# Graph network layers on one core: where, within a block of aggregation matmuls, TensorE does its small side matmuls

**Trace summary.** The page is one execution under the profiler, slowest core; times in us unless marked ns, Lnnn a source line. Parts: engine busy times, 40 slices in busy tenths (PEclk is TensorE's granted clock), DMA queues, the critical chain, the costliest instruction groups (busy, mean ns, idle before and its releaser), DMA issues.

```text
span 2343.9 us, 64465 instructions
## 1 busy us (share of the span) xinstructions
PE 2099.4 (90%) x20992; PEld 1351.1 (58%) x20992; DVE 1957.7 (84%) x5366; ACT 1049.5 (45%) x2463; POOL 725.7 (31%) x757
## 2 busy tenths in 40 slices
PE   7589999999999997799994889999999799999992
PEld 6456666666444444445452357777775377777772
DVE  7699999995898896887888578888885488888885
ACT  0177777774000001000002756666665466666654
POOL 1101111110000000000002067777772267777760
PEclk9769999999999998899997999999999999999995
DMA  3024444436988884677742544333344433333431
GB/s 102 22 97 193 192 192 192 180 168 264 310 267 266 262 274 145 188 247 246 245 138 65 198 112 102 100 100 100 99 101 134 155 93 99 100 101 99 100 81 55
DMA packets 124398, 362.58 MB, mean 155 GB/s; under 512 B 46290, under 2 KB 54204, under 8 KB 122524
## 3 DMA queue, kind: packets, MB, share of 16 engines
q1 hardware_dynamic: 93340, 315.68, 39.9%
q0 software_dynamic: 21104, 43.69, 7.7%
q10 hardware_dynamic: 9872, 2.15, 0.5%
HBM read 251.73 MB, written 109.71 MB: 154 GB/s over the span
## 4 chain that ended last, share of the span: by engine, by line
PE 50%; DVE 27%; issue 16%; DVEq 2%; ACT 2%; DMA 1%; POOL 0%; SPq 0%; ACTq 0%; POOLq 0%
PE pc L1835 19%; DVE kept L1425 8%; PE pb L1846 6%; PE pa L1822 6%; PE pb L1853 4%; PE pa L2056 4%; PE pw L1924 2%; DVE kept L1492 2%; PE pb L1924 2%; DVE kept L1420 2%; PE pa L1996 2%; DVE kept L1550 2%; DVE kept L1504 1%; DVE kept L1556 1%; DVEq L1425 1%
## 5 line engine op out<-in xcount | busy, mean ns | idle before, releaser
L717 POOL DMA_INDIRECT kept<-rel_table,big x640 | 624.9, 976 | 374.7 <-issue 191.4
L2056 PE MATMUL pa<-big,g 128*128 128x448 f16 x2744 | 543.2, 355 | 4.8 <-issue 4.8
L1835 PE MATMUL pc<-dis,hT 128*128 128x448 f16 x2304 | 462.2, 355 | 0.0
L2056 PEld LDWEIGHTS pa<-big,g 128*128 128x128 f16 x2744 | 263.3, 99 | 238.7 <-issue 12.0
L788 ACT ACTIVATE pa<-pa,big 128x128 f32<-128x128 f32 x1024 | 274.6, 356 | 251.2 <-PE pa L1822 240.2
L1835 PEld LDWEIGHTS pc<-dis,hT 128*128 128x128 f16 x2304 | 216.4, 98 | 203.2 <-issue 6.4
L1224 DVE TENSOR_SCALAR dis<-iota,big 128x448 f16<-128x448 f16 x1152 | 323.9, 345 | 0.0
L1425 DVE TENSOR_SCALAR kept<-iota,kept 128x196 f16<-128x196 f16 x1568 | 319.1, 282 | 0.0
L1996 PE MATMUL pa<-big,g 128*128 128x448 f16 x1372 | 315.9, 353 | 0.8 <-POOL big L740 0.8
L1231 DVE TENSOR_TENSOR hT<-pa,hT 128x512 f16<-128x512 f32 x256 | 175.2, 685 | 98.5 <-ACT hT L788 97.7
L788 ACT ACTIVATE big<-pw 128x784 f32 (+2 forms) x245 | 190.6, 778 | 84.7 <-PE pw L2013 40.3
(11 more groups left out here) (293 smaller groups left out, 2636.8 us busy)
## 6 DMA issues: line engine op xcount, KB each, us to landing
big<-a_dram SPq DMA_DIRECT2D x196, 784.0 KB, 4.3
a_dram<-big SPq DMA_DIRECT2D x14, 5488.0 KB, 15.2
big<-list_dram SPq DMA_DIRECT2D x128, 288.0 KB, 3.5
rel_table<-big SPq DMA_DIRECT2D x98, 256.0 KB, 2.0
kept<-rel_table,big POOLq DMA_INDIRECT x640
big<-rec_dram SPq DMA_DIRECT2D x128, 30.5 KB
out<-big SPq DMA_DIRECT2D x6, 448.0 KB
rec_dram<-kept ACTq DMA_DIRECT2D x64, 30.5 KB, 2.9
```

Of the source, the lines that this page charges most:

```text
L717: pool.indirect_dma_start(out=part_rows[:, at.q * OT + t, :], out_offset=None, in_=rel_tables[d], in_offset=bass.IndirectOffsetOnAxis(ap=r ...
L1835: mm = pe.matmul(pc[:, at.s, 0:KEYS], picks_kept[:, at.s, half, t, :], keys_hot[:, at.s, t, :], start=(t == 0 and half == 0), stop=(t == B ...
L2056: mm = pe.matmul(pa[:, s, 0:GB], g16[:, half, h, :], a_blocks[:, s, h, :], start=(h == 0 and half == 0), stop=(h == NODE_TILES - 1 and hal ...
```

**Old kernel.**

| | before |
|---|---|
| time, median of 3 runs | 2344.81 us (2344.32 to 2345.13) |
| profiled execution, time | 2345.68 us |
| its span | 2343.9 us |
| TensorE busy | 2099.4 us (90%) |
| VectorE busy | 1957.7 us (84%) |
| ScalarE busy | 1049.5 us (45%) |
| mean granted TensorE clock | 0.953 of full speed |
| chain that ended last | TensorE 50%, VectorE 27%, issue 16% |
| block matmuls of layers 1 and 2 (L2056) | 2744, 355 ns each |

**Computes.**

```python
def gcn(x, edge_index, W0, W1, W2, b0, b1, b2):
    src, dst, norm = _gcn_norm(edge_index, n)          # dis[src] * dis[dst]
    conv = lambda h, W, b: segment_sum((h @ W)[src] * norm[:, None], dst) + b
    h = relu(conv(x, W0, b0)); h = relu(conv(h, W1, b1)); h = relu(conv(h, W2, b2))
    return log_softmax(h, axis=1)

def rgcn_conv(x, src, dst, edge_type, w, W, root, bias):
    m = sum((edge_type == r)[:, None] * (x[src] @ W[r]) for r in range(4)) * w[:, None]
    return segment_sum(m, dst) + x @ root + bias

x = layernorm(x + gcn(x, ...))
x = layernorm(x + rgcn(x, ...))                        # two rgcn_conv, a relu between
```

**Change tried.** Each side matmul step was issued after a whole piece: steps 1 to 5 after pieces 1 to 5 (counted from 0), that is after source tiles 13, 20, 27, 34 and 41. Now they follow source tiles 4, 14, 24, 34 and 43, within pieces. The semaphore signals that a piece has been used and that a block is summed stay on the same matmuls. In a block with four steps the first four of these places are used. The work of the other engines and its order are unchanged.

```diff
+BESIDE_TILES = (4, 14, 24, 34, 43)
...
                                            start=(h == 0 and half == 0),
                                            stop=(h == NODE_TILES - 1 and half == 1),
                                            skip_group_check=True)
-                    mm.then_inc(piece_used if k < PIECES - 1 else block_summed, 1)
-                    if 1 <= k <= len(steps_of):
-                        (rank_in_part if layer == 1 else sum_slots)(steps_of[k - 1])
+                        if h % PIECE == PIECE - 1:
+                            mm.then_inc(piece_used if k < PIECES - 1 else block_summed, 1)
+                        if h in BESIDE_TILES[0:len(steps_of)]:
+                            (rank_in_part if layer == 1 else sum_slots)(steps_of[BESIDE_TILES.index(h)])
                     if first and s == 0 and k == PIECES // 2:
```

**Predicted.** TensorE was taken as the larger part of the chain of waits, ending on VectorE in layer 1. Terms -8.4, +1.4, +4.8 and +3.4 gave +1.2 us; clock falls of +14 us and one more in layer 1 led to 2361 us, range 2345 to 2370.

**Outcome.** Run time stayed within half a per cent, up by 0.19%.

| | before | after |
|---|---|---|
| time, median of 14 runs each | 2344.89 us (2342.51 to 2346.66) | 2349.54 us (2344.96 to 2352.09) |
| ratio after to before | | 1.0019, 95% interval 1.0011 to 1.0027 |
| span of the profiled execution | 2343.9 us | 2344.6 us |
| mean granted TensorE clock | 0.953 | 0.952 |

The kernel became slower by 4.65 us, 0.2%, where 16 us had been forecast. Behind the small difference stand two larger ones of opposite sign, one in each layer. The profiled execution after took 2346.34 us, so it lies near the fast end of its runs. At the end of layer 2 the two traces stand 4.4 us apart: worked out from the rows at 0.19 us per matmul, the last block matmul started at 1244.8 us before and at 1249.2 us after.

The account below looks back on a forecast made before the run.

Parts of the forecast that it names:

- the slow clock behind layer 2's new waits: Layer 2's later blocks: new 2.7 us waits drop the clock in some two blocks of three, 8 or 9 times 1.7, +14 us.
- Layer 1's gain: Ends of twelve layer-1 blocks: two tiles (0.77 us) leave each, counted as 0.7, so -8.4 us.
- Layer 1's first block with side steps: Layer 1's four-step block: first step waits with nine tiles fewer done, about 1.4 us lost, plus one 1.7 us clock fall.
- Layer 2's first block with side steps: Layer 2's first block, waiting 13.49 us for placed edges: 18 more matmuls left behind that wait, +3.4 us.
- Layer 2's later blocks: Twelve layer-2 blocks: a new 2.7 us wait against lost 0.59 us waits, 23.8 us against 23.4, +4.8 us together.

**Why the prediction had the direction but not the size.**

The main cause of the 4.65 us is layer 2, where the first side matmul step of a block now comes too early: with the new places in layer 2 alone the kernel took 2355.84 us against 2344.63, 11.2 us more, while with the new places in layer 1 alone it took 2337.04 us, 7.6 us less. In layer 2 VectorE must scale the block before it makes the first step's operands, so they come some 4.6 us into the block; TensorE stands there after tile 4, at 1.9 us, and waits 2.3 to 2.8 us in each block. With the first step still earlier, behind tile 0, the wait grew to about 4 us and the kernel took 2394.18 us. With the steps behind tiles 11, 20, 29, 38 and 47 instead, where TensorE hardly waits, a layer-2 block took 21.1 to 21.4 us instead of about 23.5, and the kernel 2321.95 us.

The forecast was 2361 us; the 2349.54 us measured lie inside its range, but the step that made up most of the forecast loss, the slow clock behind layer 2's new waits, did not come about. Step by step:

- **Layer 1's gain** (two tiles leave the end of each of twelve blocks: -8.4 us) was right. A block went from 21.05 to 20.30 us, and the twelve together, by the two traces, gave 9.0 us.
- **Layer 1's first block with side steps** (1.4 us for nine tiles fewer done before its wait, and one fall of the clock at 1.7 us) was right in kind and short in size: the block took 4.2 us longer, as the clock fell during the 3.77 us wait already (granted clock 0.50 at the first matmul behind it) and 20 matmuls behind it took 6.68 instead of 3.96 us, a loss of 2.7 us.
- **Layer 2's first block with side steps** (18 more matmuls behind the wait for the placed edges: +3.4 us) was right: from the first slot sum to the block's end it took 21.7 us instead of 18.1, 3.6 more.
- **Layer 2's later blocks** (+0.4 us in each of twelve, 4.8 us) were near. Nine blocks in the middle went from 23.46 to 23.84 us, by the 0.4 us that was worked out. The last two lost about 1.3 us each: VectorE's step is 3.7 us there instead of 3.9, so the blocks before had been shorter (22.2 and 22.4 us), and after the change TensorE, not VectorE, set the pace. Together the twelve lost 6.4 us without the clock.
- **The clock** (the new wait lets it fall in some two blocks of three, 8 or 9 times 1.7 us, +14 us) is the step that failed. The clock fell behind one of the twelve waits, in the trace after the change and again with layer 2 alone. A fall cost 1.7 us, as forecast: a slot sum took 0.93 instead of 0.67 us and the 20 matmuls behind it 5.39 instead of 3.94. The forecast took its share of blocks from a gap of 2.39 us at the start of layer 2, behind which 56 matmuls took 12.44 us instead of about 10.75, and treated a wait inside a block as its like. The traces part the two. Of the twelve gaps of 2.39 us at the starts of layers 1 and 2, in the six kernels timed here, ten had a slow stretch behind them; of the 24 waits of 2.3 to 2.8 us inside blocks, in the two kernels that have them, two had one. In the trace after the change the gap at the start of layer 2 was one of the two that had none (56 matmuls in 10.75 us), which gave 1.7 us back there, for no reason that the traces show.
- The other timed runs of the changed kernel held few falls too: their mean granted clock is 0.951 to 0.954, against 0.951 to 0.955 in ten runs of the kernel before, while the run with the first step behind tile 0, whose trace has eleven falls in these blocks, shows 0.944.

Without the term for layer 2's clock, and with one fall in layer 1, the prediction's own sum was +2.9 us (-8.4 + 1.4 + 1.7 + 4.8 + 3.4), near the 4.65 measured. Part of that nearness is luck, as misses of either sign stand in it: layer 2's later blocks and layer 1's first one with side steps cost 1.6 and 1.1 us more than forecast, the one fall in layer 2's blocks came on top with 1.7, layer 1's later blocks gained 0.6 us more, and the gap at the start of layer 2 kept its clock in the trace after.

The wait's length decides much of it, but not all. With the first step behind tile 0, all eleven blocks with waits of 4.0 to 4.3 us had a slow stretch and the twelfth, with 3.79 us, had none; with 2.3 to 2.8 us it was one of twelve. Yet of two waits of 2.54 us one let the clock fall and the next did not. The Trainium skill, "TensorE: Matmul & The Clock Gate", section "What's actually happening", calls the number of slow matmuls after a start run-variable, because what the clock's monitor looks at runs free of the kernel. The gap of 2.39 us at the start of layer 2, which cost 1.7 us in four of the six traces and nothing in two, agrees with that. The same page of the Trainium skill, section "HAM oscillation — how this bites in real kernels", describes a loop that pays for a slow clock at every wait. The run with 4 us waits shows this in eleven of twelve blocks, at 1.7 us or more a block, and the changed kernel does not. Why the gaps at the layers' starts and the waits inside blocks differ, and why in both traces with waits of about 2.5 us it was the first of them, some 26 us behind a wait of 17 us, that had a slow stretch, and none after it, stays open.

**What to carry to other kernels.**

When small work of one engine is spread through a long stretch of another, place its first piece where its operands are ready, counted from what the producing engine must finish first, and its last as close to the end as the producer's pace allows; even spacing is not the aim. One table of places for two producers with different lead times (here 2.7 us in layer 1, 4.6 us in layer 2) helps one and harms the other, and a small total can hide both, so time each part alone. A clock that fell behind a gap or two of a trace is no rate for a dozen waits elsewhere: give it a chance and a price, not a place in the likeliest sum.

**What the runs showed of the hardware that was not expected.**

Inside dense matmul work TensorE's clock held at 2.4 GHz through eleven of twelve waits of 2.3 to 2.8 us, in each of two traces. It fell to 1.2 GHz at all eleven waits of 4.0 to 4.3 us, for 1.7 to 2.3 us of lost time behind each, counted on the 28 matmuls that followed (7.14 to 7.71 us instead of 5.46). A single wait of 3.79 us in layer 2 did not let it fall, and those of 3.77 and 3.76 us in layer 1's first block with side steps did, in the trace after the change and in that of the new places in layer 1 alone. Shorter gaps of 2.39 us at the starts of the two layers were followed by a slow stretch in ten of twelve cases.
